# GpSimd places the edges, the first dense block is made ahead of the flag, and the pair one-hot comes from one comparison, in a graph and expert layer on one core

## The chip, the cores and the metric

The kernel runs on one core of one Trainium2 chip. The metric is the device time of one execution, in microseconds. A profiled execution gives the trace; its times count from the span's start.

## The reference, cut to what matters

```python
n = layernorm(x)                                  # x: 3125 nodes x 256
msgs = n[src] * edge_weight[:, None]              # 50000 edges, sorted by dst
x = x + segment_sum(msgs, dst, 3125) @ gnn_weight
z = layernorm(x)
# router on the mean of z picks 2 of 8 experts for all nodes
out = sum_e w[e] * (gelu(z @ W1[e] + b1[e]) @ W2[e] + b2[e])
x = x + layernorm(out + z) * gamma + beta
```

## The kernel before, in words

Nodes lie in 25 blocks of 125 (BLK). The kernel computes y = layernorm(x) @ gnn_weight first, so that the graph step only has to sum rows of y. It does so in two ways. The destinations of the first 14 blocks (DENSE) are summed through a full adjacency matrix: y stays in SBUF, and `sum_dense` multiplies matrix and y. The last 11 blocks (sparse) are summed from rows that GpSimd fetches from a table in DRAM: 187 chunks of 128 edges, each one indirect DMA (L543, `raw<-table,s_idx`) and three matmuls (`sum_chunk`, L889) with a window of weights. fp32 values are held as a high and a low part, and each product is three matmuls.

**Preparation (0 to 58 us).** For each block, TensorE transposes x (`turn_x`, L817) and multiplies it (`time_x`, L826), ScalarE keeps the transposed part (`keep_xt`) and the high part of y (`high_y`), and VectorE makes the low part (`low_y`, L1072). Statistics of x come in five batches on VectorE (`stat_batch`). SyncE's queue loads x, gated by `x_turned`, and stores y to the table (`store_rows`, L373). Between blocks the edge slots are found: GpSimd gathers five groups of edges (L519), ScalarE casts them (`cast_edges`, L619), TensorE turns them (`turn_edges`, L805), ScalarE keeps them (`keep_slots`) and floors the block numbers (`floor_blocks`), and VectorE places them (`place_slots`). `count_found` counts the edges placed; TensorE sums the count (L852), and `set_flag` compares it with the number of edges. Each engine loads that flag and branches: the fast path if all edges were placed, else a general path that does not run here. In what order the parts come is written out by hand in `among` on ScalarE and VectorE and in `edges_after` on TensorE.

**The loop (58 to 353 us).** There are 105 slots, seven (BANKS) for each dense block and seven more. The matrix of a dense block is made in groups of up to four (BANK) tiles of 128 edges, 25 tiles a block, so that six slots have four tiles and the seventh has one. A slot does, on each engine:

- VectorE `make_hots(s + 2)`: `lo_bf` (L1146), the one-hot of the source within its block, and `pair_hot` (L1151), the one-hot of block and destination times the weight, a product of `blk_hot` and `rel_wgt`. These two are made once a block (L1134 to L1142).
- ScalarE `set_lo` (L674) turns lo_bf into the fp32 tile `lo_hot`, one instruction that writes with a stride.
- TensorE `map_bank(s)` (L863) multiplies the two; ScalarE `lay_bank` (L683) and VectorE `lay_low` (L1162) write the high and low part into `adj`, runs of 5 elements in rows of 125.
- TensorE `sum_dense` (L874) sums a seventh of the block before, then `sum_chunk` takes the slot's chunks. Chunks are spread evenly from slot FIRST_CHUNK_SLOT on. When a block's sums are complete, VectorE adds x, ScalarE normalizes, TensorE turns the result (`turn_z`, L901) and SyncE stores it.

GpSimd's queue issues the gathers one after another, into a ring of nine buffers, each freed by `sum_chunk` nine chunks earlier. Its first gather waits for the flag and for the whole table (L536, L537).

**Router and experts (353 to 533 us)** use other lines, which the change leaves as they are.

## Time and profile before

| | us |
|---|---|
| median of 3 runs (533.3 to 537.09) | 536.71 |
| the profiled execution's own time | 535.36 |
| its span, first to last instruction | 533.5 |
| TensorE busy (88% of the span) | 470.3 |
| VectorE busy | 434.2 |
| GpSimd busy | 301.6 |
| ScalarE busy | 290.1 |

The mean granted clock of TensorE was 0.957 of full speed. Issuing a DMA is not counted as busy, except for GpSimd's indirect ones, whose descriptors GpSimd writes. In a timeline a bracket says how long the engine was idle before the row and for whom it waited; rows of the same kind are merged ("x4"). "Idle before" in a group is the idle time of the engine just ahead of its instructions. PE is TensorE, PEld its weight loads, DVE VectorE, ACT ScalarE, POOL GpSimd, SP SyncE.

### The profile page before, as it was taken

What the parts mean: (1) busy time and instruction counts of PE and PEld (TensorE: products, weight loads), DVE (VectorE), ACT (ScalarE), POOL (GpSimd) and SP (SyncE); (2) the same over time, 40 slices, a digit from 0 to 9 for tenths busy, and PEclk for the clock granted to TensorE, in tenths of its full rate; (3) what the DMA queues carried; (4) which work ended last, traced back from release to release, by engine and by line L of the source; (5) the groups of instructions that cost most, each with busy time, mean ns of one, the idle gap of its engine ahead of it and who ended that gap; (6) DMA issues with size and microseconds to landing.
All of it is one profiled execution on the core that took longest, in us unless ns stands there. A gap on an engine that the chain in (4) does not pass through costs nothing.

```text
span 533.5 us, 9961 instructions
## 1 busy us (share of the span) xinstructions
PE 470.3 (88%) x3575; PEld 454.3 (85%) x3575; DVE 434.2 (81%) x1062; ACT 290.1 (54%) x595; POOL 301.6 (57%) x246
## 2 busy tenths in 40 slices
PE   5676598899989999999999999951699999999994
PEld 3564498899989999989999999950699999999993
DVE  7756798798999999989999989425365789988975
ACT  2574664556566756655656656232484554554533
POOL 6620288777788787777777767700502235533432
PEclk9988979999999999999999999995599999999998
DMA  5884565777777777777777686738995011100112
GB/s 145 222 238 150 165 172 156 199 248 211 217 230 219 204 222 219 224 219 231 202 225 223 202 244 196 223 110 232 306 251 128 2 29 30 31 10 20 30 31 67
DMA packets 43988, 89.13 MB, mean 167 GB/s; under 512 B 5828, under 2 KB 27540, under 8 KB 43936
## 3 DMA queue, kind: packets, MB, share of 16 engines
q0 software_dynamic: 15984, 50.40, 32.4%
q1 hardware_dynamic: 27952, 38.07, 25.0%
...
q14 instruction: 23, 0.19, 0.1%
...
## 4 chain that ended last, share of the span: by engine, by line
PE 60%; DVE 21%; ACT 6%; DMA 5%; issue 5%; POOL 1%; SPq 1%; DVEq 0%; POOLq 0%; ACTq 0%
PE ps_d L874 15%; PE ps_adj L961 9%; PE ps_s L889 8%; PE ps_adj L863 8%; PE ps_d L977 6%; PE ps_s L977 6%; DVE pair_hot L1151 5%; PE ps_t L961 3%; DVE adj L1162 2%; DVE lo_bf L1146 2%; PE ps_adj L826 2%; DMA raw<-table,s_idx 2%; DVE win_wgt L1183 1%; POOL raw L543 1%; DVE n_stats L1058 1%
## 5 line engine op out<-in xcount | busy, mean ns | idle before, releaser
L543 POOL DMA_INDIRECT raw<-table,s_idx x187 | 222.1, 1188 | 95.0 <-issue 78.0
L874 PE MATMUL ps_d<-y_rows,adj 125*125 125x256 f32 x1050 | 147.8, 288 | 3.6 <-DVE adj L1162 3.6
L874 PEld LDWEIGHTS ps_d<-y_rows,adj 125*125 125x125 f32 x1050 | 130.1, 186 | 4.5 <-DVE adj L1162 4.4
L674 ACT CAST lo_hot<-lo_bf 128x500 f32<-128x500 bf16 (+1 forms) x98 | 97.2, 994 | 47.0 <-DVE lo_bf L1146 46.6
L1151 DVE TENSOR_TENSOR pair_hot<-blk_hot,rel_wgt 128x500 f32<-128x500 bf16 (+1 forms) x98 | 106.3, 1084 | 0.0
L863 PE MATMUL ps_adj<-pair_hot,lo_hot 128*125 128x125 f32 x700 | 94.1, 275 | 7.1 <-ACT lo_hot L674 5.9
L863 PEld LDWEIGHTS ps_adj<-pair_hot,lo_hot 128*125 128x125 f32 x700 | 85.9, 191 | 8.9 <-ACT lo_hot L674 7.0
L889 PE MATMUL ps_s<-raw,win_wgt 128*125 128x256 f32 x561 | 86.7, 287 | 3.9 <-DMA raw<-table,s_idx 2.4
L683 ACT CAST adj<-ps_adj 125x500 fp32r<-125x500 f32 (+1 forms) x98 | 57.8, 590 | 46.1 <-PE ps_adj L863 45.8
L889 PEld LDWEIGHTS ps_s<-raw,win_wgt 128*125 128x125 f32 x561 | 75.3, 190 | 5.4 <-issue 3.6
L1353 DVE TENSOR_TENSOR h_l<-h_x,h_h 128x378 fp32r<-128x378 f32 (+1 forms) x72 | 50.5, 703 | 21.0 <-ACT h_x L768 20.2
L1162 DVE TENSOR_TENSOR adj<-ps_adj,adj 125x500 fp32r<-125x500 f32 (+1 forms) x98 | 60.8, 620 | 6.1 <-ACT adj L683 6.1
L765 ACT ACTIVATE h_h<-ps_adj,b_s 128x378 fp32r<-128x378 f32 (+1 forms) x54 | 30.2, 559 | 48.2 <-PE ps_adj L961 47.9
L961 PE MATMUL ps_adj<-zt,w_h 128*128 128x378 f32 (+1 forms) x216 | 47.2, 342 | 4.7 <-DVE w_l L1239 4.7
L561 POOL TENSOR_TENSOR res<-res,bias_b 125x768 f32<-125x768 f32 (+1 forms) x9 | 16.7, 1856 | 57.8 <-DVE res L1232 30.7
L572 POOL TENSOR_TENSOR y_out<-w_raw,gb 125x768 f32<-125x768 f32 x7 | 12.9, 1839 | 61.2 <-DVE w_raw L1399 61.2
L1146 DVE TENSOR_TENSOR lo_bf<-lo_row,d_lo 128x500 bf16<-128x500 bf16 (+1 forms) x98 | 45.9, 469 | 1.4 <-issue 0.9
L961 PEld LDWEIGHTS ps_adj<-zt,w_h 128*128 128x128 f32 x216 | 38.2, 197 | 5.9 <-DVE w_l L1239 4.5
L768 ACT ACTIVATE h_x<-ps_adj,b_s 128x378 f32<-128x378 f32 (+1 forms) x54 | 30.0, 556 | 5.4 <-DVE h_l L1353 5.0
L826 PE MATMUL ps_adj<-gw_mid,xt 128*125 128x256 f32 x100 | 29.9, 428 | 2.4 <-ACT xt L605 2.2
L961 PE MATMUL ps_adj<-zt,w_l 128*128 128x378 f32 (+1 forms) x108 | 27.8, 340 | 0.0
L1232 DVE TENSOR_SCALAR res<-x_sb,z_rstd,z_shift 125x256 f32<-125x256 f32 x25 | 22.9, 969 | 4.8 <-DMA x_sb<-x_rows 4.5
...
## 6 DMA issues: line engine op xcount, KB each, us to landing
...
raw<-table,s_idx POOLq DMA_INDIRECT x187, 4.5
...
```

What stands on the lines that cost most here:

```text
L543: pool.indirect_dma_start(out=raw[:, c % RING, :, :].rearrange("p h d -> p (h d)").bitcast(F32), out_offset=None, in_=table, in_offset=bas ...
L674: act.copy(lo_hot[:, u % 3, 0:n, :].rearrange("p t l -> p l t"), lo_bf[:, u % 3, :, 0:n]).then_inc(lo_set, 1)
L683: act.copy(to.rearrange("p k (t d) -> p t k d", d=TILE), ps_adj[u % 3][0:BLK, 0:n * BLK].rearrange("p (t k d) -> p t k d", t=n, d=TILE)).t ...
L863: mm = pe.matmul(ps_adj[u % 3][0:BLK, t * BLK:t * BLK + BLK], lo_hot[:, u % 3, t, :], pair_hot[:, u % 3, t, :, :].rearrange("p k d -> p (k ...
L874: mm = pe.matmul(ps_d[i % 2][0:BLK, 0:dim], adj[0:BLK, i % 2, a, b, :], y_rows[0:BLK, b, y, :], start=(b == 0 and n == 0), stop=(b == bloc ...
L889: mm = pe.matmul(ps_s[g % 2][0:BLK, 0:dim], win_wgt[:, j, w, REACH:REACH + BLK], raw[:, c % RING, y, :], start=(j == 0 and n == 0), stop=( ...
L961: mm = pe.matmul(ps_hidden[m % 4][:, 0:PAD * (hi - lo)].rearrange("p (t n) -> p t n", n=PAD), wt[:, e, k, f * P:f * P + P], zt[:, lo:hi, z ...
L977: mm = pe.matmul(ps_sum[(SPAN_TILES * b + j) % 4][0:BLK, 0:dim], h[:, b, m, j * PAD:j * PAD + BLK], wt[:, m // FB, m % FB, :], start=(n == ...
L1146: dve.tensor_tensor(lo_bf[:, u % 3, :, 0:n], lo_row[:, :, 0:n], d_lo[:, at].unsqueeze(1).to_broadcast([P, BLK, n]), ALU.is_equal).then_inc ...
L1151: dve.tensor_tensor(pair_hot[:, u % 3, 0:n, :, :], blk_hot[:, i % 2, :, own].rearrange("p k t -> p t k").unsqueeze(3).to_broadcast([P, n, ...
L1162: dve.tensor_tensor(adj[0:BLK, i % 2, 1, :, at].rearrange("p k (t d) -> p t k d", d=TILE), ps_adj[u % 3][0:BLK, 0:n * BLK].rearrange("p (t ...
L1353: dve.tensor_tensor(h_l[:, b, m, 0:cols], h_x[:, m % 2, 0:cols], h_h[:, b, m, 0:cols].bitcast(F32), ALU.subtract).then_inc(h_low, 1)
```

## The change

1. **Edges.** `cast_edges` moves from ScalarE to GpSimd, and so does `place_slots` from VectorE, as `place_dense`, `place_sparse` and `check_sparse` in plain two-operand steps. Each of the five groups has its own `e_f`. VectorE's `count_found` keeps two counting instructions and the sum. GpSimd clears `win_wgt` in two parts, and `blk_row` is gone.
2. **Order of the preparation.** x is loaded further ahead of the stores; the statistics come earlier; the edges are turned after blocks 10, 12, 14, 17 and 19.
3. **First dense block ahead of the flag.** The seven slots of the first matrix are run by TensorE, ScalarE and VectorE between the preparation and the branch, with the count after the first and the flag after the sixth. The loop starts at slot 7, and so do the chunks.
4. **Pair one-hot.** `d_pair` holds 5 times the block plus the destination within the tile (plus 1024 where the edge is outside). `pair_hot` is one comparison of it with 0 to 124. The weight goes in through ScalarE: `set_lo` is one ACTIVATE a tile, up to four a slot, with the weight as per-partition scale.
5. **Pitch.** A row of `adj` takes 128 elements instead of 125.

```diff
-FIRST_CHUNK_SLOT = 4
+FIRST_CHUNK_SLOT = 7
...
+ADJ_PITCH = 128
+ZERO_PART = 7
...
-    pair_hot = sb1("pair_hot", [P, 3, BANK, blocks, TILE])
-    blk_hot = sb1("blk_hot", [P, 2, blocks, TILES], BF16)
-    rel_hot = sb1("rel_hot", [P, TILE, TILES], BF16)
-    rel_wgt = sb1("rel_wgt", [P, 2, TILE, TILES])
+    pair_hot = sb1("pair_hot", [P, 3, BANK, BLK])
...
-    d_rel = sb1("d_rel", [P, tiles_all], BF16)
+    d_pair = sb1("d_pair", [P, tiles_all], BF16)
...
-    adj = sb1("adj", [P, 2, 2, blocks, BLK], F32R)
+    adj = sb1("adj", [P, 2, 2, blocks, ADJ_PITCH], F32R)
...
     load_rows(X_FIRST, 5, x_in[0])
-    sp.wait_ge(x_turned, 1)
     load_rows(5, 10, x_in[1])
-    sp.wait_ge(x_turned, 5)
+    sp.wait_ge(x_turned, 3)
     load_rows(10, 15, x_in[2])
+    sp.wait_ge(x_turned, 8)
+    load_rows(15, 20, x_in[3])
     store_rows(0, 5)
-    sp.wait_ge(x_turned, 10)
-    load_rows(15, 20, x_in[3])
-    store_rows(5, 10)
-    sp.wait_ge(x_turned, 15)
+    sp.wait_ge(x_turned, 13)
     load_rows(20, 25, x_in[4])
...
     pool.wait_ge(counted, 7)
-    pool.tensor_copy(lo_row[:, :, :], iota_i[:, :].unsqueeze(2).to_broadcast([P, BLK, BANK]))
...
+    pool.tensor_copy(iota_b[:, :], iota_i[:, :])
+    pool.tensor_copy(lo_row[:, :, :], iota_i[:, :].unsqueeze(2).to_broadcast([P, BLK, BANK])).then_inc(rows_set, 1)
+    zeros = win_wgt[:, :, :, :].rearrange("p j h n -> p j (h n)").bitcast(F32)
+    pool.memset(zeros[:, 0:ZERO_PART, :], 0.0)
...
+    def cast_edges(g):
...
+        pool.wait_ge(edge_in[g], 16)
+        pool.tensor_copy(e_f[0:n, g, :, :], e_raw[0:n, g, :, 0:2].rearrange("p e f -> p f e")).then_inc(edge_cast, 1)
+    def place_dense(g):
...
+        pool.wait_ge(wgt_kept, g + 1)
+        pool.tensor_tensor(d_rel[:, at], d_raw[:, 1, at], tile_f[:, at], ALU.subtract).then_inc(away_set, 1)
+        pool.wait_ge(away_set, 6 * h + 1)
+        pool.tensor_scalar(d_away[:, at], d_rel[:, at], float(TILE // 2), None, ALU.subtract).then_inc(away_set, 1)
+        pool.wait_ge(away_set, 6 * h + 2)
+        pool.tensor_tensor(d_away[:, at], d_away[:, at], d_away[:, at], ALU.mult).then_inc(away_set, 1)
+        pool.wait_ge(away_set, 6 * h + 3)
+        pool.tensor_scalar(found_t[:, at], d_away[:, at], float((TILE // 2 + 1) ** 2), 1024.0, ALU.is_ge,
+                           ALU.mult).then_inc(away_set, 1)
+        pool.wait_ge(floored, 3 * h + 3)
+        d_five, d_first = tile_f[:, at], d_away[:, at]
+        pool.tensor_scalar(d_five, d_blk[:, at], float(TILE), None, ALU.mult).then_inc(away_set, 1)
+        pool.wait_ge(away_set, 6 * h + 5)
+        pool.tensor_tensor(d_rel[:, at], d_rel[:, at], d_five, ALU.add)
+        pool.tensor_scalar(d_first, d_blk[:, at], float(BLK), None, ALU.mult).then_inc(away_set, 1)
+        pool.wait_ge(away_set, 6 * h + 6)
+        pool.tensor_tensor(d_lo[:, at], d_raw[:, 0, at], d_first, ALU.subtract)
+        pool.tensor_tensor(d_pair[:, at], d_rel[:, at], found_t[:, at], ALU.add).then_inc(placed, 1)
+    def place_sparse(g):
...
+        pool.wait_ge(s_split, 1 + groups[g][1] // per_group)
+        pool.tensor_copy(s_idx[:, at], s_raw[:, 0, at])
+        pool.tensor_tensor(s_low[:, at], s_wgt[:, at], s_high[:, at].bitcast(F32), ALU.subtract)
+        pool.tensor_tensor(s_rel[:, at], s_raw[:, 1, at], win_f[:, :, :].rearrange("p g j -> p (g j)")[:, at],
+                           ALU.subtract).then_inc(placed, 1)
+    def check_sparse():
...
+        pool.wait_ge(placed, NGR)
+        pool.tensor_tensor(u, rel, least_f[:, :].unsqueeze(1).to_broadcast(by_block), ALU.subtract)
+        pool.tensor_tensor(t, rel, wide_f[:, :].unsqueeze(1).to_broadcast(by_block), ALU.subtract).then_inc(checked, 1)
+        pool.wait_ge(checked, 1)
+        pool.tensor_tensor(u, u, t, ALU.mult).then_inc(checked, 1)
...
+    find_edges(1)
+    find_edges(2)
+    cast_edges(0)
+    find_edges(3)
+    cast_edges(1)
+    find_edges(4)
+    cast_edges(2)
+    cast_edges(3)
+    cast_edges(4)
+    place_dense(0)
+    place_sparse(1)
+    place_dense(2)
+    pool.memset(zeros[:, ZERO_PART:CHUNKS + 1, :], 0.0).then_inc(win_zero, 1)
+    place_sparse(3)
+    place_dense(4)
+    check_sparse()
+    pool.wait_ge(checked, 2)
...
+    among = {2: [lambda: root_batch(1)], 7: [lambda: root_batch(2)], 11: [lambda: keep_slots(0)],
+             12: [lambda: floor_blocks(0), lambda: root_batch(3)], 13: [lambda: keep_slots(1), lambda: high_slots(1)],
+             15: [lambda: keep_slots(2)], 16: [lambda: floor_blocks(2)],
+             17: [lambda: root_batch(4)], 18: [lambda: keep_slots(3), lambda: high_slots(3)], 19: [keep_b1],
+             20: [lambda: keep_slots(4)], 21: [lambda: floor_blocks(4)]}
...
+        for t in range(n):
+            at = TILES * (u // BANKS) + BANK * (u % BANKS) + t
+            a = act.activation(lo_hot[:, u % 3, t, :], lo_bf[:, u % 3, :, t], ACT.Copy, scale=d_wgt[:, at:at + 1])
+        a.then_inc(lo_set, 1)
...
     for u in range(AHEAD):
         set_lo(u)
+    act.wait_ge(x_turned, blocks)
+    act.wait_ge(n_stat, 2 * len(batches))
+    for s in range(BANKS):
+        lay_bank(s)
+        set_lo(s + AHEAD)
     act.wait_ge(flag_set, 1)
     act.wait_ge(z_cleared, 1)
     act.wait_ge(edge_turned, NGR)
-    act.wait_ge(x_turned, blocks)
-    act.wait_ge(n_stat, 2 * len(batches))
     flag = act.value_load(regular[0:1, 0:1])
     with act.If(flag > 0):
-        for s in range(steps + DRAIN):
+        for s in range(BANKS, steps + DRAIN):
             for q, b in ended(s - 3):
                 high_z(q, b)
...
-    edges_after = {7: 0, 9: 1, 11: 2, 12: 3, 14: 4}
+    edges_after = {10: 0, 12: 1, 14: 2, 17: 3, 19: 4}
...
     pe.wait_ge(y_low, blocks)
+    for s in range(BANKS):
+        map_bank(s)
+        if s == 2:
+            pe.wait_ge(b1_kept, 1)
+            pe.wait_ge(found_all, 1)
+            pe.matmul(ps_one[0:1, 300:301], found_sum[:, :], ones[:, 0:1], start=True,
+                      stop=True).then_inc(found_all, 1)
     pe.wait_ge(flag_set, 1)
     flag = pe.value_load(regular[0:1, 0:1])
     with pe.If(flag > 0):
-        for s in range(steps + DRAIN):
+        for s in range(BANKS, steps + DRAIN):
             if s < BANKS * DENSE:
                 map_bank(s)
...
+        dve.wait_ge(checked, 2)
+        dve.tensor_scalar(d_away[:, :], found_t[:, :], 0.5, 0.0, ALU.is_lt, ALU.add,
+                          accum_out=found[:, 0:1])
+        dve.tensor_scalar(found_u[:, :], found_u[:, :], 0.0, 0.0, ALU.is_le, ALU.add,
+                          accum_out=found[:, 1:2]).then_inc(slots, 1)
         dve.wait_ge(slots, 1)
...
         at = slice(TILES * i + BANK * m, TILES * i + BANK * m + n)
-        if m == 0:
...
+        if m == 0 and i % 5 == 0:
...
+        dve.tensor_tensor(pair_hot[:, u % 3, 0:n, :], iota_b[:, :].unsqueeze(1).to_broadcast([P, n, BLK]),
+                          d_pair[:, at].unsqueeze(2).to_broadcast([P, n, BLK]), ALU.is_equal).then_inc(hot_made, 1)
...
+    among = {0: [lambda: count_segment(1)], 1: [lambda: stat_batch(1)], 2: [lambda: count_segment(2)],
+             3: [lambda: scale_batch(1)], 4: [lambda: count_segment(3)], 5: [lambda: stat_batch(2)],
+             6: [lambda: count_segment(4)], 8: [lambda: scale_batch(2)], 10: [lambda: stat_batch(3)],
+             13: [lambda: scale_batch(3)], 15: [lambda: stat_batch(4)], 18: [lambda: scale_batch(4)],
+             20: [lambda: make_hots(0)], 23: [lambda: make_hots(1)]}
...
+    window_at = {max(0, step_of_chunk(CHUNKS * (h // 2) + HALF_WIN * (h % 2)) - AHEAD): h for h in range(2 * sparse)}
...
+    for s in range(BANKS):
+        make_hots(s + AHEAD)
+        if s == 0:
+            count_found()
+        if s in window_at:
+            dve.wait_ge(win_zero, 1)
+            dve.wait_ge(placed, 2)
+            make_window(window_at[s])
+        lay_low(s)
+        if s == BANKS - 2:
+            set_flag()
```

## Rows read from the trace of the kernel before

**Rows 1.** The page, part 1: busy time (share) and instructions of each engine

```profile
PE 470.3 (88%) x3575; PEld 454.3 (85%) x3575; DVE 434.2 (81%) x1062; ACT 290.1 (54%) x595; POOL 301.6 (57%) x246
```

**Rows 2.** By stretch: length, busy PE, PEld, DVE, ACT, POOL, then clock, DMA

```profile
12.00:58.00 46.00, 32.18 (x152) 24.85 (x152) 29.77 (x109) 26.38 (x75) 12.31 (x8) 0.93 0.69 193
58.00:69.00 11.00, 5.83 (x42) 5.16 (x43) 9.78 (x17) 7.37 (x10) 5.34 (x4) 0.95 0.68 207
69.00:75.00 6.00, 6.00 (x31) 5.99 (x30) 5.93 (x13) 3.30 (x5) 4.78 (x5) 0.53 0.64 169
75.00:90.00 15.00, 13.64 (x116) 13.23 (x115) 13.71 (x25) 7.61 (x10) 12.26 (x10) 1.00 0.52 146
90.00:353.00 263.00, 255.11 (x2172) 251.98 (x2171) 233.31 (x483) 154.47 (x308) 199.70 (x171) 1.00 0.73 217
```

**Rows 3.** Groups of TensorE, 12 to 58 us: busy, mean ns, idle before

```profile
L826 PE MATMUL ps_adj<-gw_mid,xt 128*125 128x256 f32 x92 | 27.3, 426 | 2.3 <-ACT xt L605 2.2
...
L805 PE MATMUL ps_s<-ident,e_f 125*128 125x125 f32 (+3 forms) x10 | 1.9, 272 | 4.8 <-ACT e_f L619 4.8
...
L852 PE MATMUL ps_d<-ones,found_sum 128*1 128x1 f32 x2 | 0.2, 163 | 4.6 <-DVE found_sum L1119 4.6
```

**Rows 4.** Timeline of TensorE, preparation: start, duration, operation

```profile
32.87 1.03 PE L826 MATMUL ps_adj<-gw_mid,xt 128*125 128x256 f32 x4
...
50.67 1.99 PE L826 MATMUL ps_adj<-gw_mid,xt 128*125 128x256 f32 x4
```

**Rows 5.** Chain of waits, 57 to 90 us: start, duration, what

```profile
58.16 3.20 DMA table<-y_rows
...
62.75 5.65 DMA raw<-table,s_idx
```

**Rows 6.** Timeline of VectorE, 0 to 92 us: the last rows of y

```profile
56.92 0.87 DVE L1072 SCALAR_TENSOR_TENSOR y_rows<-ps_adj,n_rstd,y_rows 125x256 fp32r<-125x256 f32 x2
```

**Rows 7.** Timeline of GpSimd, 0 to 92 us

```profile
2.98 0.70 POOL L505 CAST blk_row<-iota_i 128x625 bf16<-128x625 int32 x1
...
24.45 5.14 POOL L534 MEMSET win_wgt<- 128x6048 f32 x1
...
62.75 0.98 POOL L543 DMA_INDIRECT raw<-table,s_idx  x1 [33.16 <-issue]
```

**Rows 8.** The page, part 5: GpSimd adding two inputs

```profile
L561 POOL TENSOR_TENSOR res<-res,bias_b 125x768 f32<-125x768 f32 (+1 forms) x9 | 16.7, 1856 | 57.8 <-DVE res L1232 30.7
```

**Rows 9.** Chain of waits, 100 to 112 us: the loop's pieces on TensorE

```profile
105.44 0.72 PE ps_s L889 x6
106.16 0.87 PE ps_adj L863 x8
107.03 1.42 PE ps_d L874 x12
```

**Rows 10.** Groups by line and form, 90 to 345 us: count, busy, mean ns

```profile
L543 POOL DMA_INDIRECT raw<-table,s_idx x170 | 199.3, 1172 | 57.0 <-issue 40.5 <-PE ps_s L889 16.5
...
L1151 DVE TENSOR_TENSOR pair_hot<-blk_hot,rel_wgt 128x500 f32<-128x500 bf16 x72 | 86.4, 1201 | 0.0
...
L674 ACT CAST lo_hot<-lo_bf 128x500 f32<-128x500 bf16 x72 | 80.0, 1112 | 38.2 <-DVE lo_bf L1146 38.0
...
L1162 DVE TENSOR_TENSOR adj<-ps_adj,adj 125x500 fp32r<-125x500 f32 x73 | 49.3, 676 | 3.4 <-ACT adj L683 3.4
...
L683 ACT CAST adj<-ps_adj 125x500 fp32r<-125x500 f32 x73 | 46.6, 638 | 32.7 <-PE ps_adj L863 32.6
...
L1171 DVE TENSOR_TENSOR win_hot<-iota_f,s_rel 128x360 f32<-128x360 f32 x9 | 4.7, 528 | 0.0
```

**Rows 11.** Timeline, 180 to 200 us: a gather issued inside pair_hot

```profile
187.25 1.19 DVE L1151 TENSOR_TENSOR pair_hot<-blk_hot,rel_wgt 128x500 f32<-128x500 bf16 x1
...
187.72 1.55 POOL L543 DMA_INDIRECT raw<-table,s_idx  x1 [0.30 <-issue]
```

**Rows 12.** Timeline of ScalarE: 125 elements with one per-partition operand

```profile
27.00 0.42 ACT L635 ACTIVATE d_tmp<-d_raw,shifts 128x125 f32<-128x125 f32 x1
```

More of the change, by code:

```diff
@@ L521, in find_edges @@
                     in_offset=bass.IndirectOffsetOnAxis(ap=at_i[0:n, g:g + 1], axis=0)).then_inc(edge_in[g], 16)
+            def cast_edges(g):
+                n = groups[g][2]
+                pool.wait_ge(edge_in[g], 16)
+                pool.tensor_copy(e_f[0:n, g, :, :], e_raw[0:n, g, :, 0:2].rearrange("p e f -> p f e")).then_inc(edge_cast, 1)
+            def place_dense(g):
+                at = slice(groups[g][1], groups[g][1] + groups[g][2])
+                h = [h for h in range(NGR) if groups[h][0] == "dense"].index(g)
+                pool.wait_ge(wgt_kept, g + 1)
[16 more added lines that the diff above has]
+                pool.tensor_tensor(d_pair[:, at], d_rel[:, at], found_t[:, at], ALU.add).then_inc(placed, 1)
@@ L529, in _ @@
             find_segments(4)
-            for g in range(1, NGR):
-                find_edges(g)
+            find_edges(1)
[15 more added lines that the diff above has]
+            pool.wait_ge(checked, 2)
             pool.memset(z_sb[96:P, :, :], 0.0).then_inc(z_cleared, 1)
-            pool.wait_ge(z_cleared, 1)
-            pool.memset(win_wgt[:, :, :, :].rearrange("p j h n -> p (j h n)").bitcast(F32), 0.0).then_inc(win_zero, 1)
             pool.wait_ge(flag_set, 1)
@@ L1295, in route @@
                 assert routed[0] == ROUTE_BIAS
-            dve.wait_ge(win_zero, 1)
             dve.wait_ge(flag_set, 1)
             flag = dve.value_load(regular[0:1, 0:1])
-            window_at = {max(0, step_of_chunk(CHUNKS * (h // 2) + HALF_WIN * (h % 2)) - AHEAD): h for h in range(2 * sparse)}
-            assert len(window_at) == 2 * sparse
             with dve.If(flag > 0):
-                for s in range(steps + DRAIN):
+                for s in range(BANKS, steps + DRAIN):
                     for q, b in ended(s - 3):
```

100 lines of the change are left out of this document (17 added, 83 removed).

## The prediction

> **What bounds the kernel now.** I read the page's busy line first: TensorE is busy 88% of the span and VectorE 81% [rows 1]. Such a mean hides stages, so the busy time by stretch comes next [rows 2]. From 90 to 353 us TensorE is busy 255.1 of 263 us at the full clock (2.4 GHz), VectorE 233.3, GpSimd 199.7. TensorE bounds the loop, and 7.9 us is all that its waits cost there. The start is looser: 32.2 of 46 us busy from 12 to 58 us, 5.8 of 11 us from 58 to 69 us, and from 69 to 75 us the granted clock is 0.53, near the lower level of 1.2 GHz, just behind that idle stretch. After 353 us the change touches nothing. So a gain is to be had in three places: the preparation, the handover to the loop, and the 3% that TensorE waits in it.
>
> How much TensorE must do in the loop follows from its pieces [rows 9]: 8 records of the map take 0.87 us (a slot of four tiles), 12 of the dense sum 1.42 us and 6 of the chunks 0.72 us, 0.118 us each. Fourteen maps of 6 x 0.87 + 0.22 are 76.2 us, 1050 dense records 124.3, 561 chunk records 66.5, 25 turns of z at 0.22 us 5.5: 272.5 us. Before, the first chunk starts when its gather lands, 62.75 + 5.65 = 68.4 us [rows 5], with five maps done (4.4 us). The rest, 268.1 us of work, ends at 353 us and takes 284.6: 16.5 us more. Of these the slow clock takes 6 x 0.47 = 2.8, idle time 1.4 (75 to 90 us) and 7.9 [rows 2]; 4.4 stay unnamed.
>
> **The preparation.** The last rows of y are made at 57.8 us [rows 6]. One block costs TensorE 0.87 us (four records; a burst of them shows as 1.03) and 0.22 us for turning x: 25 blocks are 27 us of work. It waited 4.8 us for ScalarE's `e_f` and 4.6 us for the count [rows 3], and behind the idle time a block takes 1.99 us instead of 1.03 [rows 4], for two or three blocks each time: about 4 us more. The change takes both waits out: the casts run on GpSimd, which is idle after 29.6 us [rows 7], and the edges are turned three to five blocks later, when their gathers have long landed; the count is behind the last block. That is 13.4 us. Against it I put 1 us for x loads that are asked for by another rule and for coupling between the engines. Last y at about 45.5 us. Bounds: 43 (no new wait) and 51 (the lost clock stays, and statistics on VectorE wait for a late load). The table's stores are ordered behind more loads; the last takes 3.2 us [rows 5], so the table is in by 50 us or so, and the flag hides it. If it were later than the flag, it would cost what it is late.
>
> **GpSimd's new work** isn't shown before. Two inputs of 768 elements take 1.86 us [rows 8], so 125 take about 0.35 with the start; a cast of 625 takes 0.70 [rows 7], so one input of 125 about 0.22. A dense group has five of the first and four of the second, 2.6 us, near 3 with its waits. Three groups are 9 us, two sparse ones 2, the rest of the clearing 3.1 (11 parts of 18 of 5.14 [rows 7]), the check 1.6, five casts 2. The last edges were asked for before win_wgt was cleared at 24.4 us [rows 7]; with 5.65 us to land [rows 5], as an estimate, and a microsecond or two for the new order the casts end near 32 us. The placing then takes 16 us: 48 us. By half the price it would be 40, by double 64. I take 48, since the rows are of the same engine and the same kind. VectorE's count follows, at 49 us.
>
> **The first block ahead of the flag.** Its slots lie on ScalarE: four ACTIVATEs for lo_hot, then the high part. An ACTIVATE of 125 elements with one per-partition operand takes 0.42 us [rows 12]: four are at most 1.7 us if none overlaps the next. At least they take 0.8: lay_bank's 0.64 for the same 500 elements [rows 10], and three more starts. Today's single cast takes 1.11 us [rows 10]. I take 1.25, the middle, since part of the 0.42 is a start that the next one may overlap. The Trainium skill, "ScalarE: Activation LUTs", section "What ACT_TABLE_LOAD costs", speaks against the split: it gives each ACTIVATE a fixed 186 ns, 93 more for a per-partition operand, and an overlap of 93, which makes an estimate of 1.25 us for four, more than the one instruction they replace. The row of 0.42 us agrees with its 0.38. Up to the sixth lay_bank, on which the flag's slot ends, ScalarE has six casts of 1.25, a small one of 0.35 and six lay_banks of 0.64 [rows 10], 11.7 us from 45.5 on: 57.2, and 0.4 for VectorE behind it, flag at 57.6. The first gather is issued 1.4 us behind its release, as before (61.4 to 62.75 [rows 5]), and lands 5.65 us later: the first chunk starts at about 65 us, 3.4 us earlier than before. By then TensorE has done eight maps and the first part of a dense sum, 7.4 us of work, 3.0 more than before. Together 6.4 us. Moving the chunks from slot 4 to slot 7 costs nothing by itself: they lie among 98 slots instead of 101.
>
> **The loop on VectorE.** `pair_hot` is now one comparison with both inputs broadcast, as `win_hot` is, which takes 0.53 us for 360 elements [rows 10]: about 0.67 for 500, against 1.20. It is bounded above by 1.20 (the mixed types and not the strides set the old price) and below by 0.47, half the slope. The making of blk_hot, rel_hot and rel_wgt goes, three instructions over 875 elements a block, near 1 us by win_hot's price an element. Over 90 to 353 us: 72 x 0.53 + 11 x 1.0 = 49 us, from 233 to 184 busy. This is not the gain; VectorE was not the bound. The gain is the waits of TensorE behind it, 7.9 us of which I leave 1.5 for transfers and for z, and the 1.4 before 90 us: 7.8 us in all.
>
> **The gathers.** GpSimd takes 1.17 us a gather [rows 10] and 0.30 of its queue: 187 are 275 us, nearly the loop. A gather issued inside pair_hot runs until 0.8 us behind the end of it, as if it began there: 187.72 + 1.55 = 189.27, and pair_hot ends at 188.44 [rows 11]. So the price of a gather depends on VectorE. The Trainium skill, "SBUF — State Buffer", section "Who interferes with whom", says that a VectorE instruction with two SBUF inputs contends with a GpSimd instruction that reads SBUF; the trace agrees, with 1.55 us here. With pair_hot at half its length the wait is met half as often and is half as long: the excess over the 0.98 us of the first gather [rows 7], 0.19 in the mean, falls to about 0.08, a gather costs 1.36 with the queue, and 1.9 of them a slot are 2.6 us, under TensorE's 2.74. If it stays at 1.17, gathers set the end (a rival).
>
> **The pitch.** TensorE reads 125 columns from `adj` as from the chunk's window, which lies at another pitch: 0.118 us each in both [rows 9]. ScalarE and VectorE write runs of five either way. I take nothing; bounds: 0.3 us a slot either way on both, hidden on both engines.
>
> **The sum.** The first chunk at 65 us, 272.5 - 7.4 = 265.1 us of work, 2.8 us of slow clock again (TensorE idles some 5 us before that chunk), 4.4 unnamed, 1.5 of waits: the loop ends at 338.8 us instead of 353, 14.2 us earlier. The profiled time of 535.4 becomes 521. That execution lies 1.3 us under the median of 536.71, inside the runs' spread. A measurement of this kernel can tell about 1%, 5.4 us, from no change.
>
> **The rivals.**
> 1. *The flag comes late through GpSimd.* If the small steps cost double, the check ends near 64 us less what it would have waited for ScalarE anyway, I say 58; VectorE stands at the count, four slots follow, and the first chunk starts near 75 us, 10 us later than in the sum: 531, say 530 with the work done meanwhile. For it: a gather stretches from 0.98 us [rows 7] to 1.55 beside VectorE [rows 11]. Against: few instructions of VectorE in the preparation have two SBUF inputs.
> 2. *Gathers become the bound*, because pair_hot stays slow or the excess stays. 187 x 1.47 = 275 us from 59 us, then 5.65 us for the last to land [rows 5] and 0.7 for its sums: 340; 523. For it: GpSimd's queue waited only 16.5 us for TensorE [rows 10].
> 3. *More than that*: the preparation ends at 43 us and the clock holds. 2.5 + 2.8 + 1 more: 515; with some of the unnamed 4.4 us 512.
> 4. *Slower: ScalarE becomes the bound of the loop.* It is busy 154.5 us in the 93 slots behind 90 us [rows 2], 83.7 of them in lo_hot (80.0 for four tiles [rows 10], the rest for one), 0.76 us a slot without lo_hot. It decides the time once `set_lo` takes over 2.74 - 0.76 = 2.0 us. At 2.2 us, 91 slots are 0.22 longer each: 521 + 20 = 541. For it: today's cast pays two elements' time for one, and if reading every fourth bf16 is what costs, four are 4 x 0.55. Against: 4 x 0.42 is under 2.0 even without overlap.
> That the change doesn't do what it says, the first block ahead of the flag, could only be if the flag's chain still waited for the table; it ends near 50 us.
>
> **How the numbers follow.** The sum as it stands: 0.56 (516 to 526 is its own range). Rival 1: 0.16, half of it within 1% of no change. Rival 2: 0.12. Rival 3: 0.09. Rival 4: 0.07. Faster by over 1% (under 531.3): 0.84; within 1%: 0.09; slower: 0.07. The range takes in rivals 1 to 3 and leaves rival 4 out: 509 to 532.
>
> **What would show it.** Right: low_y's last row at 44 to 47 us; no wait for `e_f` or the count in TensorE's preparation; flag at 56 to 60 us, first chunk at 63 to 67; pair_hot of 500 elements at 0.6 to 0.7 us; set_lo near 1.25 us a slot; gathers of 1.06 us in the mean; TensorE busy 99% from 90 us to the end of the loop, which falls at 336 to 341 us. Wrong: TensorE waiting for lo_hot in most slots, or for the gathers; VectorE standing at the count for long; the clock near 0.5 for more than 6 us; or an unnamed loss that grows.

## The result, and the profile after

The changed kernel takes 530.6 us (median of 10 runs, 528.95 to 531.74), the kernel before on the same chip 534.77 us (median of 10). The ratio is 0.9917, with a 95% interval of 0.9898 to 0.9936: 4 us faster, where 14 to 16 were forecast, and just inside the 1% that a measurement of this kernel can tell. The profiled execution has a span of 527.6 us and a time of its own of 529.77, against 533.5 and 535.36 before.

The page of the changed kernel, part 1 (beside [rows 1]):

```profile
PE 470.5 (89%) x3575; PEld 456.7 (87%) x3575; DVE 381.2 (72%) x1005; ACT 305.1 (58%) x842; POOL 290.3 (55%) x288
```

VectorE has 53 us less to do and the span is 6 us shorter: VectorE was not the bound, as the prediction said. Where the rest went shows by stretch. Columns as in [rows 2]: length, busy PE, PEld, DVE, ACT, POOL, then clock, DMA share, GB/s.

```profile
45.00:58.00 13.00, 7.03 (x37) 6.60 (x38) 5.77 (x15) 6.80 (x21) 7.23 (x17) 0.63 0.25 80
58.00:69.00 11.00, 7.46 (x34) 6.64 (x33) 8.89 (x19) 7.43 (x22) 3.10 (x3) 0.67 0.16 50
69.00:75.00 6.00, 3.81 (x22) 3.84 (x23) 1.32 (x4) 1.82 (x5) 4.65 (x5) 0.76 0.76 212
...
90.00:353.00 263.00, 252.34 (x2147) 248.88 (x2147) 191.68 (x458) 170.10 (x527) 173.33 (x169) 1.00 0.72 217
```

From 45 to 75 us TensorE is idle 39% of the time and the other three 47 to 50%, and TensorE's granted clock is 0.63 to 0.76. The preparation ends about where it was forecast, and the loop waits less, but in the 30 us between them no engine is full. The timeline of VectorE, ScalarE and, at the end, TensorE there (in brackets the idle time ahead of the instruction, and what ended it):

```profile
43.92 0.48 DVE L1132 SCALAR_TENSOR_TENSOR y_rows<-ps_adj,n_rstd,y_rows 125x256 fp32r<-125x256 f32 x1
44.65 0.67 DVE L1174 TENSOR_TENSOR pair_hot<-iota_b,d_pair 128x500 f32<-128x500 bf16 x1
47.45 0.63 ACT L738 CAST adj<-ps_adj 125x500 fp32r<-125x500 f32 x1 [1.19 <-PE ps_adj L916]
52.41 0.52 DVE L1148 TENSOR_SCALAR_CACHE_REDUCE d_away<-found_t 128x350 f32<-128x350 f32 x1 [7.09 <-POOL found_u L570]
53.31 0.67 DVE L1182 TENSOR_TENSOR adj<-ps_adj,adj 125x500 fp32r<-125x500 f32 x1
54.34 1.29 ACT L728 ACTIVATE lo_hot<-lo_bf,d_raw 128x125 f32<-128x125 bf16 x4 [4.58 <-DVE lo_bf L1170]
63.81 0.14 DVE L1233 TENSOR_SCALAR regular<-ps_d 1x1 int32<-1x1 f32 x1
71.19 0.59 PE L942 MATMUL ps_s<-raw,win_wgt 128*125 128x256 f32 x3 [2.65 <-DMA raw<-table,s_idx]
```

The last row of y is made at 44.4 us (57.8 in [rows 6]). Then VectorE stands for 7.09 us at the count, for GpSimd's check, in the first of the seven slots ahead of the flag. Behind it in its queue are `lay_low(0)`, whose input from `lay_bank(0)` was there at 48.1 us, and every further `lo_bf`, so ScalarE waits 4.58 us in turn. The flag comes at 63.8 us and the first chunk at 71.2, 2.7 us later than before.

Why the check is late, on GpSimd's timeline (one one-input and one two-input step of place_dense(0), the clearing, two steps of place_dense(4), the check's last):

```profile
32.26 0.57 POOL L536 TENSOR_SCALAR d_away<-d_rel 128x125 f32<-128x125 f32 x1
32.91 0.40 POOL L538 TENSOR_TENSOR d_away<-d_away 128x125 f32<-128x125 f32 x1
33.40 0.67 POOL L540 TENSOR_SCALAR found_t<-d_away 128x125 f32<-128x125 f32 x1
...
42.34 3.18 POOL L591 MEMSET win_wgt<- 128x3696 f32 x1
...
50.18 0.40 POOL L550 TENSOR_TENSOR d_pair<-d_rel,found_t 128x100 bf16<-128x100 f32 x1
...
51.80 0.58 POOL L570 TENSOR_TENSOR found_u<-found_u,win_f 128x187 f32<-128x187 f32 x1
```

The placing starts at 31.8 us and takes 20.6, not 16: the three dense groups take 4.8, 4.9 and 4.3 us instead of 3 each.

The groups of 90 to 345 us, beside [rows 10]:

```profile
L605 POOL DMA_INDIRECT raw<-table,s_idx x169 | 173.3, 1026 | 77.7 <-PE ps_s L942 46.1 <-issue 31.5
...
L728 ACT ACTIVATE lo_hot<-lo_bf,d_raw 128x125 f32<-128x125 bf16 x292 | 96.0, 400 | 26.7 <-DVE lo_bf L1170 26.4
...
L1182 DVE TENSOR_TENSOR adj<-ps_adj,adj 125x500 fp32r<-125x500 f32 x72 | 48.7, 676 | 17.0 <-ACT adj L738 16.3
L1174 DVE TENSOR_TENSOR pair_hot<-iota_b,d_pair 128x500 f32<-128x500 bf16 x70 | 47.0, 671 | 0.0
L738 ACT CAST adj<-ps_adj 125x500 fp32r<-125x500 f32 x72 | 45.8, 636 | 33.2 <-PE ps_adj L916 33.1
```

`pair_hot` takes 0.67 us instead of 1.20, a gather 1.03 instead of 1.17, and GpSimd now waits 46 us for TensorE (16.5 before): it is no bound of the loop as a whole.

### The profile page after: what moved, and what is told of

It reads as the page before. It is cut to its first block, busy times and chain, and to the rows that moved or that the text cites. A ratio compares the mean times of both kernels' runs of the same rounds, so it can differ in the third digit from the quotient of the medians.

```text
span 527.6 us, 10179 instructions
## 1 busy us (share of the span) xinstructions
PE 470.5 (89%) x3575; PEld 456.7 (87%) x3575; DVE 381.2 (72%) x1005; ACT 305.1 (58%) x842; POOL 290.3 (55%) x288
## 4 chain that ended last, share of the span: by engine, by line
PE 71%; DVE 8%; DMA 6%; ACT 5%; POOL 4%; issue 4%; SPq 1%; POOLq 0%; ACTq 0%; DVEq 0%; PEldq 0%
PE ps_d L927 20%; PE ps_adj L916 13%; PE ps_s L942 11%; PE ps_adj L1021 9%; PE ps_d L1037 7%; PE ps_s L1037 6%; PE ps_t L1021 3%; DMA raw<-table,s_idx 2%; ACT lo_hot L728 2%; DMA e_raw<-in_edge_rows_dram,at_i 1%; PE ps_t L954 1%; DMA w_raw<-in_L_ffn_W_dram 1%; DMA z_cols<-z_ring 1%; PE ps_adj L884 1%; ACT z_ring L759 1%
## 5 line engine op out<-in xcount | busy, mean ns | idle before, releaser
L605 POOL DMA_INDIRECT raw<-table,s_idx x187 | 192.7, 1031 | 95.2 <-issue 47.8
L927 PE MATMUL ps_d<-y_rows,adj 125*125 125x256 f32 x1050 | 150.3, 291 | 0.5 <-DVE adj L1182 0.5
L728 ACT ACTIVATE lo_hot<-lo_bf,d_raw 128x125 f32<-128x125 bf16 x350 | 114.8, 399 | 32.1 <-DVE lo_bf L1170 31.8
L927 PEld LDWEIGHTS ps_d<-y_rows,adj 125*125 125x125 f32 x1050 | 132.5, 189 | 0.7 <-DVE adj L1182 0.7
L916 PE MATMUL ps_adj<-pair_hot,lo_hot 128*125 128x125 f32 x700 | 97.6, 283 | 8.8 <-ACT lo_hot L728 3.0
L916 PEld LDWEIGHTS ps_adj<-pair_hot,lo_hot 128*125 128x125 f32 x700 | 89.0, 197 | 10.7 <-issue 6.9
L942 PE MATMUL ps_s<-raw,win_wgt 128*125 128x256 f32 x561 | 84.1, 282 | 4.4 <-DMA raw<-table,s_idx 2.8
L942 PEld LDWEIGHTS ps_s<-raw,win_wgt 128*125 128x125 f32 x561 | 73.6, 186 | 6.0 <-issue 5.3
L1174 DVE TENSOR_TENSOR pair_hot<-iota_b,d_pair 128x500 f32<-128x500 bf16 (+1 forms) x98 | 61.0, 622 | 0.0
L623 POOL TENSOR_TENSOR res<-res,bias_b 125x768 f32<-125x768 f32 (+1 forms) x9 | 16.7, 1854 | 57.8 <-DVE res L1265 30.5
L1228 DVE TENSOR_TENSOR z_ring<-ps_t,z_ring 128x252 fp32r<-128x252 f32 x25 | 10.5, 420 | 26.7 <-ACT z_ring L759 26.6
```

The costliest lines, as they stand in the source:

```text
L605: pool.indirect_dma_start(out=raw[:, c % RING, :, :].rearrange("p h d -> p (h d)").bitcast(F32), out_offset=None, in_=table, in_offset=bas ...
L728: a = act.activation(lo_hot[:, u % 3, t, :], lo_bf[:, u % 3, :, t], ACT.Copy, scale=d_wgt[:, at:at + 1])
L916: mm = pe.matmul(ps_adj[u % 3][0:BLK, t * BLK:t * BLK + BLK], lo_hot[:, u % 3, t, :], pair_hot[:, u % 3, t, :], start=True, stop=True)
L927: mm = pe.matmul(ps_d[i % 2][0:BLK, 0:dim], adj[0:BLK, i % 2, a, b, 0:BLK], y_rows[0:BLK, b, y, :], start=(b == 0 and n == 0), stop=(b == ...
L942: mm = pe.matmul(ps_s[g % 2][0:BLK, 0:dim], win_wgt[:, j, w, REACH:REACH + BLK], raw[:, c % RING, y, :], start=(j == 0 and n == 0), stop=( ...
L1174: dve.tensor_tensor(pair_hot[:, u % 3, 0:n, :], iota_b[:, :].unsqueeze(1).to_broadcast([P, n, BLK]), d_pair[:, at].unsqueeze(2).to_broadca ...
```

## The experiments

Twelve kernels ran, in three groups of four on one chip each. The kernel before stood at 534.86 us in the first group, 535.74 and 535.59 in the second and third, so across groups the ratio is the better measure. Flag, first chunk and the end of the loop's last sums are from each run's own trace, in us.

| kernel | time | ratio to before (95%) | flag | first chunk | sums end |
|---|---|---|---|---|---|
| before | 534.77 | 1 | 53.6 | 68.5 | 353.5 |
| changed | 530.6 | 0.9917 (0.9898 to 0.9936) | 63.8 | 71.2 | 347.4 |
| b_count_late | 525.17 | 0.9817 (0.9786 to 0.9847) | 59.9 | 67.1 | 342.9 |
| x_no_count | 524.77 | 0.9795 (0.9764 to 0.9827) | 58.0 | 65.6 | 342.5 |
| e_pair_only | 529.62 | 0.9885 (0.9854 to 0.9917) | 53.5 | 68.2 | 347.6 |
| d_start | 529.19 | 0.9886 (0.9855 to 0.9916) | 62.3 | 70.0 | 347.1 |
| h_double_clear | 534.31 | 0.9972 (0.9953 to 0.9991) | 66.6 | 74.4 | 350.7 |
| c_clear_late | 529.32 | 0.9861 (0.9824 to 0.9897) | 62.3 | 70.0 | 347.1 |
| a_pitch | 530.73 | 0.9907 (0.9877 to 0.9936) | 63.6 | 71.4 | 348.0 |
| f_count_and_start | 525.4 | 0.9803 (0.9773 to 0.9833) | 58.2 | 65.8 | 342.8 |
| w_warm | 524.7 | 0.9795 (0.9765 to 0.9826) | 59.6 | 67.2 | 341.7 |
| g_all | 523.77 | 0.9761 (0.9729 to 0.9793) | 58.7 | 66.6 | 342.7 |
| k_early_flag | 521.01 | 0.9719 (0.9689 to 0.9749) | 54.2 | 63.6 | 338.1 |
| l_early_warm | 520.74 | 0.9709 (0.9676 to 0.9742) | 53.4 | 63.2 | 338.7 |

### The count, three slots later

```diff
-                if s == 0:
+                if s == 3:
                     count_found()
...
-                if s == 2:
+                if s == 4:
                     pe.wait_ge(b1_kept, 1)
```

> The changed kernel with VectorE's count three slots later (behind make_hots(5) instead of make_hots(2)) and TensorE's count matmul behind the map of slot 4 instead of slot 2. Theory 1, the gain was lost because VectorE stands 7.1 us at the count ahead of lay_low(0) and of all hots behind it: lay_low(0) comes at about 48.5 us instead of 53.3, the flag near 59 to 60 us instead of 63.8, the first chunk near 67, and the time falls by 4 to 5 us against the changed kernel, to about 526. Theory 2, the flag is held by ScalarE's and TensorE's chain and the half clock anyway: the flag moves by less than 1.5 us and the time stays within 1.5 us of 530.6. Theory 3, the loss lies in the loop or after it: the flag moves, but the end does not.

Measured 525.17 us, 5.4 less than the changed kernel. VectorE and ScalarE in its trace:

```profile
47.10 0.68 DVE L1182 TENSOR_TENSOR adj<-ps_adj,adj 125x500 fp32r<-125x500 f32 x1 [1.90 <-ACT adj L738]
54.31 0.52 DVE L1148 TENSOR_SCALAR_CACHE_REDUCE d_away<-found_t 128x350 f32<-128x350 f32 x1 [1.61 <-POOL found_u L570]
59.93 0.13 DVE L1233 TENSOR_SCALAR regular<-ps_d 1x1 int32<-1x1 f32 x1
```

`lay_low(0)` starts at 47.1 instead of 53.3 us; the stand of 7.09 us is one of 1.61, though the check itself ended later than before the edit (54.3). Not one instruction more or less runs: the place of the count in VectorE's queue, with TensorE's small matmul moved to match, is worth 5.4 us. Theory 1 holds, theories 2 and 3 fall.

### Without the count

```diff
-                dve.wait_ge(checked, 2)
...
+                dve.memset(found_sum[:, :], float(edges) / P).then_inc(found_all, 1)
```

> The changed kernel with the count left out: found_sum is set to the number that makes the flag true, so that neither VectorE nor the flag waits for GpSimd's check (GpSimd still does it). It leaves the check of the input's regularity out of the result. It bounds what any re-ordering of the count can give. Theory 1: VectorE goes on at once at 46 us, flag at 57.5 to 59 us, as the prediction had it, first chunk near 65 us, time 5 to 6.5 us under the changed kernel, about 525. Theory 2: flag at 62 us or later, gain under 2 us.

Flag at 58.0, first chunk at 65.6, near the prediction's 57.6 and 65: the count is what lay between these and 63.8 and 71.2. That they agree so closely is in part luck, as ScalarE's first `set_lo`, its sixth `lay_bank` and VectorE's `lay_low(5)`, behind which the flag is set, show:

```profile
43.56 2.47 ACT L728 ACTIVATE lo_hot<-lo_bf,d_raw 128x125 f32<-128x125 bf16 x8
54.94 0.63 ACT L738 CAST adj<-ps_adj 125x500 fp32r<-125x500 f32 x1 [0.42 <-PE ps_adj L916]
57.37 0.67 DVE L1176 TENSOR_TENSOR adj<-ps_adj,adj 125x500 fp32r<-125x500 f32 x1
```

ScalarE's chain took 12.0 us where 11.7 were forecast, but it began 1.9 us earlier than forecast, at 43.56 us. Behind its end at 55.57 us the flag still took 2.4 us and not 0.4, because `make_hots(7)` and the first window stand ahead of `lay_low(5)` on VectorE. The two misses cancel.

The time, 524.77 us, is level with the later count, though its first chunk came 1.4 us earlier. Two losses show in the traces. The granted clock is 1.00 when that chunk comes but, behind the idle stretch ahead of it, 0.50 from 68 to 70 us, and the next slot's chunks start at 69.4 us, 3.7 behind it, where the slots behind take 2.7 to 3.2. And at the end of the loop, where slots have no map any more and follow one another every 2.0 us with two chunks each, TensorE waited for the last gathers:

```profile
338.59 0.62 PE L942 MATMUL ps_s<-raw,win_wgt 128*125 128x256 f32 x3 [0.33 <-DMA raw<-table,s_idx]
339.49 0.62 PE L942 MATMUL ps_s<-raw,win_wgt 128*125 128x256 f32 x3 [0.28 <-DMA raw<-table,s_idx]
341.38 1.08 PE L942 MATMUL ps_s<-raw,win_wgt 128*125 128x256 f32 x6
```

### The pair part alone

On the kernel before: `d_pair` worked out by VectorE in place_slots, `pair_hot` by one comparison, `set_lo` by four scaled ACTIVATEs; apart from the weight, nothing moved between engines, and there is no block ahead of the flag.

```diff
+                    tick(dve.scalar_tensor_tensor(out=found_t[:, at], in0=d_rel[:, at], scalar=-4.0, in1=d_rel[:, at],
+                                                  op0=ALU.add, op1=ALU.mult))
+                    dve.tensor_scalar(found_t[:, at], found_t[:, at], 4.5, 1024.0, ALU.is_ge, ALU.mult)
...
+                    tick(dve.scalar_tensor_tensor(out=d_pair[:, at], in0=d_blk[:, at], scalar=float(TILE),
+                                                  in1=d_rel[:, at], op0=ALU.mult, op1=ALU.add))
+                    dve.tensor_tensor(d_pair[:, at], d_pair[:, at], found_t[:, at], ALU.add).then_inc(placed, 1)
```

> The kernel before with one part of the change alone: pair_hot by one comparison, the weight brought in by four ACTIVATEs a slot, and the pair number worked out in VectorE's place_slots (some 12 small VectorE instructions more in the preparation). If the loop gained what its waits say (7 to 8 us between the first chunk and the last sums in the changed kernel), this alone gives 5 to 8 us: 527 to 530 where the kernel before has 534.8, with the first chunk still at 68 to 70 us. If the loop's gain came from the preparation or from GpSimd's order instead: within 2 us of the kernel before.

529.62 us: 5.2 less than before, and as good as the whole change. The first chunk is where it was (68.2 us) and from it to the last sums it takes 279.5 us instead of 285.0. So the loop's part of the change is worth 5 to 6 us, and all that the changed kernel did to its first 70 us, with the casts, the placing on GpSimd and the block ahead of the flag, came to nothing as it stood.

### The start, and the clearing

In `d_start` the first part of the clearing goes behind the last gather of edges:

```diff
-            pool.memset(zeros[:, 0:ZERO_PART, :], 0.0)
...
             find_edges(4)
+            pool.memset(zeros[:, 0:ZERO_PART, :], 0.0)
             cast_edges(2)
```

> The changed kernel with the first part of the clearing (7 of 19 rows of win_wgt, 3.2 us) moved from the start of GpSimd's queue to behind its last gather of edges, where it waits for data. Theory 3a, that early memset holds off VectorE's two casts at 3 us (2.40 us instead of 0.53) and with them the whole preparation: find_segments(0) comes at 5.9 to 6.2 us instead of 7.4, the last low_y 1 to 1.4 us earlier; the time falls by 1 us or so if the preparation's end still counts, by 0 if GpSimd's placing (now 1 to 3 us later or as late) sets the flag. If the early memset does not matter: casts stay at 2.4 us and no time moves.

VectorE's casts at 3 us, in the changed kernel (with the early memset, which takes 2.05 us and not 3.2) and then in this one:

```profile
2.97 2.40 DVE L1089 CAST iota_f<-iota_i 128x125 f32<-128x125 int32 x1
3.24 2.05 POOL L507 MEMSET win_wgt<- 128x2352 f32 x1
3.30 2.25 DVE L1090 CAST tile_f<-tile_i 128x350 f32<-128x350 int32 x1
```

```profile
2.97 0.41 DVE L1089 CAST iota_f<-iota_i 128x125 f32<-128x125 int32 x1
3.30 0.33 DVE L1090 CAST tile_f<-tile_i 128x350 f32<-128x350 int32 x1
```

The early memset held them off for 2 us, as theory 3a said; the flag comes 1.5 us earlier and the time falls by 1.4 us in the medians, 0.3% in the ratios. The intervals of the two ratios overlap, so the gain is likely and not certain. Of the 1.2 us by which the first chunk is earlier, 0.3 is left at the last sums: from 69 to 75 us the granted clock was 0.50, where it was 0.76 in the changed kernel.

In `h_double_clear` the second clearing is done twice, in `c_clear_late` it is moved behind the check:

```diff
             pool.memset(zeros[:, ZERO_PART:CHUNKS + 1, :], 0.0).then_inc(win_zero, 1)
+            pool.wait_ge(win_zero, 1)
+            pool.memset(zeros[:, ZERO_PART:CHUNKS + 1, :], 0.0).then_inc(win_zero, 1)
             place_sparse(3)
```

> The changed kernel with GpSimd's second clearing (3.18 us) done twice, ahead of place_sparse(3) and the check; the edit adds work to GpSimd alone. Theory 1: the check is on the path to the flag one for one: check 3.2 us later, flag at 67.0, first chunk at 74.4, time up by 3 to 3.3 us to about 533.7. Theory 2, the check has slack against ScalarE: less than 1 us.

> The changed kernel with its count where it was, but GpSimd's second clearing (3.18 us) moved from ahead of place_sparse(3) to behind the check. Theory 1 as the reverse of the doubled clearing, which cost 3.7 us: the check 3.2 us earlier, VectorE's stand at the count 7.1 - 3.2 = 3.9 us, flag at 60.7, time 3 to 3.5 us under the changed kernel, 527.3. Theory 2: under 1 us.

Doubled, it costs 3.7 us by the medians (2.9 by the ratios): the check ends 2.8 us later, the flag comes 2.8 us later, the first chunk 3.2. GpSimd's chain stands on the path one for one. Moved away, it gave 1.3 us by the medians (3.0 by the ratios, so the size of the gain stays open), flag and first chunk 1.5 and 1.2 us earlier, not 3.2, and the last sums only 0.3, again with a granted clock of 0.50 from 69 to 75 us. The trace shows why the flag gained so little:

```profile
43.45 0.50 POOL L556 TENSOR_TENSOR s_low<-s_raw,s_high 128x85 f32<-128x85 f32 x1
43.91 0.77 POOL L557 TENSOR_TENSOR s_rel<-s_raw,win_f 128x85 f32<-128x85 f32 x1
...
50.31 0.58 POOL L570 TENSOR_TENSOR found_u<-found_u,win_f 128x187 f32<-128x187 f32 x1
50.83 3.18 POOL L594 MEMSET win_wgt<- 128x3696 f32 x1
50.93 0.52 DVE L1149 TENSOR_SCALAR_CACHE_REDUCE d_away<-found_t 128x350 f32<-128x350 f32 x1 [5.00 <-POOL found_u L570]
```

The check ended at 50.9 us instead of 52.4, 1.7 us short of what the edit took out. Of these, 0.9 had been lost before the point where the clearing had stood: the last edges came 0.7 us later in this execution, which is not shown to be the edit's doing. The two small steps that took the clearing's place, now beside VectorE's last hots, took 0.50 and 0.77 us where they had 0.33 and 0.34, 0.6 us more.

### The pitch

```diff
-ADJ_PITCH = 128
+ADJ_PITCH = 125
```

> The changed kernel with the matrix pitch back at 125 (ADJ_PITCH = 125), all else as changed. Prediction and theory 1: the pitch does nothing, 530.6 us within 1 us, lay_bank 0.63 and lay_low 0.68 us as with 128. Rival: the pitch of 125 makes the writes of ScalarE and VectorE or the reads of TensorE slower, 1 to 3 us more.

530.73 us, ratio 0.9907 against 0.9917: the pitch does nothing that can be measured.

### What is left: the clock, and the flag's own place

`f_count_and_start` is the later count with the first clearing moved, as in `d_start` (the "moved clearing" of the texts below). `w_warm` is the later count with matmuls that nobody reads, into a bank that is free then:

```diff
+            def keep_warm(n):
+                for _ in range(n):
+                    pe.matmul(ps_d[1][0:BLK, 0:dim], y_rows[0:BLK, 0, 0, 0:BLK], y_rows[0:BLK, 0, 0, :], start=True, stop=True)
```

> The later count and the moved first clearing together. If the two losses are separate places on one path, they add up: 530.6 - 5.4 - 1.4 = 523.8 us, the last low_y near 43 us, the flag near 58, the first chunk near 65.5. Rival: the end is by now set by the gathers of the last slots (with the count left out the first chunk came 1.4 us earlier than with the later count, and the end only 0.4 us): then 524.8 or so, hardly better than the later count alone.

> The later count, with matmuls that nobody reads on TensorE: 4 behind each of the seven maps ahead of the flag, 24 ahead of the wait for the flag, 24 ahead of the wait for the first gather (0.118 us each at the full clock), so that TensorE has no idle microseconds there. Theory: the half clock behind the idle time costs the maps ahead of the flag 0.8 us each and the first pieces behind it 2 to 2.5 us (map 1.88 instead of 0.87, dense part 2.13 instead of 1.42). Granted clock above 0.9 from 58 to 75 us and 2 to 3 us less than the later count alone: 522.5 to 523. Rival: the gathers' stream sets the end, so that only 0.5 us or nothing is gained; a third way, the dummies delay the maps or the first chunk and it gets 1 us slower.

> Later count, moved first clearing and the matmuls that nobody reads (4 behind each map ahead of the flag, 24 ahead of the flag's wait, 24 ahead of the first gather's). The later count with the moved clearing had its first chunk 1.3 us earlier than the later count alone, but ran at half clock until 71.8 us and gained nothing. If the half clock ate it, the three together give what each trace says: 525.2 - 1.3 - 1.2 = 522.7 us, clock 1.00 from 58 to 75 us. If the end is bound elsewhere (the last gathers, the stage behind the loop): 524.7 again.

`f_count_and_start` started its first chunk 1.3 us earlier than `b_count_late` and gained nothing (525.4 and 525.17 us; the ratios' intervals overlap). TensorE in both, first `f_count_and_start`, then `w_warm`:

```profile
65.80 0.97 PE L942 MATMUL ps_s<-raw,win_wgt 128*125 128x256 f32 x3 [2.55 <-DMA raw<-table,s_idx]
66.57 1.88 PE L916 MATMUL ps_adj<-pair_hot,lo_hot 128*125 128x125 f32 x8
68.11 2.90 PE L927 MATMUL ps_d<-y_rows,adj 125*125 125x256 f32 x12
70.81 1.14 PE L942 MATMUL ps_s<-raw,win_wgt 128*125 128x256 f32 x6
```

```profile
67.16 0.59 PE L943 MATMUL ps_s<-raw,win_wgt 128*125 128x256 f32 x3 [1.54 <-DMA raw<-table,s_idx]
67.59 1.03 PE L917 MATMUL ps_adj<-pair_hot,lo_hot 128*125 128x125 f32 x8
68.38 1.68 PE L928 MATMUL ps_d<-y_rows,adj 125*125 125x256 f32 x12
69.89 0.87 PE L943 MATMUL ps_s<-raw,win_wgt 128*125 128x256 f32 x6
```

At the low clock one map, one dense part and the wait for them take 5.0 us from chunk to chunk; at the full one 2.7. The granted clock of 58 to 69 us was 0.50 in the first and 1.00 in the second. Its sums ended 1.2 us earlier than with the later count alone, but the stage behind them took 180.9 us of span instead of 179.7, so that only 0.5 us of the median is left, within the intervals. With all three (`g_all`) the granted clock was 0.50 from 68 to 70 us, just behind the first chunk, in spite of the dummies, and of the expected gain a part came: 523.77 us. The clock's price is shown in the pieces; that filling the idle time pays in the total is not.

`k_early_flag` sets the flag earlier instead. Nothing in the flag needs the slots: the count's matmul goes behind the map of slot 3, `set_flag` behind `lay_low(3)`, on top of `f_count_and_start`.

```diff
-                if s == 4:
+                if s == 3:
                     pe.wait_ge(b1_kept, 1)
...
-                if s == BANKS - 2:
+                if s == 3:
                     set_flag()
```

> Later count and moved clearing, and the flag itself two slots earlier: the count's matmul behind the map of slot 3 instead of 4, set_flag behind lay_low(3) instead of lay_low(5), so that the flag waits for two slots of ScalarE's chain less. If ScalarE's chain of set_lo and lay_bank is what holds the flag once the check does not (1.9 us a slot): flag at 54.5 us instead of 58.2, first gather landed at 62, first chunk at 62 to 62.5 instead of 65.8, and the time falls by 3 to 3.5 us against the two edits alone, to about 522. If the half clock eats it again: 524 to 525.

> The early flag with matmuls that nobody reads: 4 behind each of the seven maps and 8 ahead of the first gather's wait. If clock and flag are the two things left on the path: first chunk at 62, clock near 1.00 from 58 us on, 520.5 to 521.5 us. If the dummies only take TensorE's time, or the gathers at the end of the loop bind: no better than the early flag alone.

521.01 us, ratio 0.9719 (0.9689 to 0.9749): 4.4 us below the two edits alone and 9.6 below the changed kernel, a version that beats both. First two lines of `f_count_and_start`, the count and the window ahead of its flag, then the trace of `k_early_flag`:

```profile
52.56 0.52 DVE L1148 TENSOR_SCALAR_CACHE_REDUCE d_away<-found_t 128x350 f32<-128x350 f32 x1 [1.11 <-POOL found_u L569]
56.14 0.52 DVE L1191 TENSOR_TENSOR win_hot<-iota_f,s_rel 128x360 f32<-128x360 f32 x1
```

```profile
52.68 0.52 DVE L1148 TENSOR_SCALAR_CACHE_REDUCE d_away<-found_t 128x350 f32<-128x350 f32 x1 [2.09 <-POOL found_u L569]
54.16 0.14 DVE L1233 TENSOR_SCALAR regular<-ps_d 1x1 int32<-1x1 f32 x1
55.65 1.07 POOL L605 DMA_INDIRECT raw<-table,s_idx  x1 [2.43 <-issue]
61.77 2.02 PE L927 MATMUL ps_d<-y_rows,adj 125*125 125x256 f32 x9 [0.19 <-DVE adj L1182]
63.62 0.53 PE L942 MATMUL ps_s<-raw,win_wgt 128*125 128x256 f32 x3
63.99 1.04 PE L916 MATMUL ps_adj<-pair_hot,lo_hot 128*125 128x125 f32 x8
```

The flag came earlier by another way than was expected. It was not ScalarE's chain that held it: in `f_count_and_start` VectorE works almost without a pause from the count at 52.56 us to the flag at 58.18, through two more slots and the first window (1.5 us), and the sixth `lay_bank` had ended at 56.1. In `k_early_flag` the count is no earlier (52.68 us), but only `lay_low(3)` stands between it and the flag.

The first chunk waits for nothing: its gather is there, and TensorE comes from work; the granted clock rose from 0.50 to 1.00 between 63 and 64 us, and the map behind the chunk already runs at the full clock. The flag was 4 us earlier and the first chunk 2.2. Of the 4.7 us at the last sums (338.1 instead of 342.8) another 2.3 are the low clock that no longer follows: from the first chunk to the next slot's it takes 2.7 us instead of 5.0. With dummies on top nothing more comes (520.74 us), the second half of what was expected of `l_early_warm`. VectorE still stands 2.09 us at the count, so there may be more in GpSimd's chain; this was not tried.

## Why the prediction was wrong

By its steps:

- *Preparation.* Last y at 44.4 us, 45.5 forecast. Both waits of TensorE went. Right.
- *GpSimd's new work.* Mis-sized, and this is one half of the failed step. The two-input step was taken at 0.35 us and measured 0.40 to 0.51 for 125 elements, the one-input step at 0.22 and measured 0.52 to 0.67. The cast in [rows 7] that it was taken from is no row of such a step. The three dense groups take 14.0 us together instead of 9, and the check ends at 52.4 us instead of 48.
- *The flag.* The other half: the sum took the flag's time from ScalarE's chain alone and gave VectorE's count no place in it. But `count_found` stands in slot 0, ahead of `lay_low(0)` and of all hots of the slots behind it, so that the seven slots and the check do not run side by side but one behind the other. The flag came at 63.8 us, not 57.6, and the first chunk at 71.2, not 65. Even a check at 48 us would have held `lay_low(0)` at 49. Which half weighs more the runs don't say. By the one for one of `h_double_clear`, a check 4.4 us earlier puts the flag near 59.4 us (an estimate), and the later count alone put it at 59.9: either mends about four of its six microseconds. The run without the count gives 58.0 and 65.6, but through an earlier start of ScalarE's chain and a longer stretch of VectorE behind it (2.4 us and not 0.4, `make_hots(7)` and the first window), which the sum had left out. Rival 1 was this mechanism, and it had 0.16. It was named in the text with the right words (VectorE stands at the count) and priced as if only a check near 58 us would matter. That its total, 530, is the time is luck: it had the first chunk at 75 us, 3.8 us too late, and a loop 2.4 us too short.
- *set_lo.* 1.29 us for four, 1.25 taken. By the figures of the Trainium skill, "ScalarE: Activation LUTs", section "What ACT_TABLE_LOAD costs", they come to an estimate of 1.25 us, and the trace agrees with 1.29.
- *pair_hot* 0.67 us, as forecast; VectorE from 90 to 353 us busy for 191.7 us, 184 forecast.
- *The loop.* From the first chunk to the last sums 276.2 us for 265.1 us of work: 11.1 over, where 8.7 was forecast; from the same two points the kernel before takes 285.0 us for 268.1, 16.9 over. The gain is 5.8 us, not 7.8 (and the work done ahead of the flag beside it, as forecast): [rows 2] showed 7.9 us of TensorE not busy from 90 to 353 us, and of this only the waits for `adj` (3.6 us before, 0.5 now) and a part of the rest went. The pair part alone gave the same, 5.5 us. The step is right in kind and 2 us too large.
- *Gathers* 1.03 us in the mean, 1.06 forecast. *Pitch* nothing, as forecast.
- *Not seen:* the early memset holds VectorE's casts, 1.4 us at the start.
- *The slow clock* was put at 2.8 us behind the first chunk. In the changed kernel the next slot's chunks come 4.2 us behind the first instead of 2.7, so it cost about 1.5 us there. It also stretched the maps ahead of the flag, but these hang on ScalarE; the run at the full clock, `w_warm`, had its flag 0.3 us ahead of `b_count_late`.

The sum with the measured terms: 353.5 in the kernel before, less 3.0 us of work done earlier, less 5.8 us of waits, and 2.7 us for the later first chunk is 347.4, the trace's end. With the count out of the way the end is 342.5, and the forecast of 338.8 is still 3.7 us off: 0.6 at the first chunk, 3.1 in the loop, the slow clock and the last gathers among them; their shares were not measured, and why the loop's gain is 5.8 us and not 7.8 stays open beyond that. `k_early_flag` reaches 338.1 and 521.0 us, the forecast's numbers, by a change that the forecast was not about.
